# Moving half of the shared expert's tiles behind the routed steps, and attention with the routing in between

## The chip, the cores and the metric

One Trainium2 chip, one core. The metric is device time in microseconds of the program on that core, as a median of runs. Engines are named as in the profile: PE is TensorE, DVE is VectorE, ACT is ScalarE, POOL is GpSimd, SP is SyncE. "us" is microseconds.

## The reference, cut to what matters

For 8 x 512 rows `q` of width 256, with 1024 keys and values of width 256, a shared feed-forward network of hidden width 1024, and 8 experts of the same size, of which each row uses two:

```
xn = layernorm(q)                                     # 4096 rows x 256
scale = xn[:, ::128].reshape(8, 1024)                 # 4 normalized rows of each batch scale its keys
attn = softmax((xn @ k.T) * scale[:, None, :]) @ v
shared = gelu(xn @ Wfc_s + bfc_s) @ Wproj_s + bproj_s
probs = softmax(xn @ Wr);  p, i = top_k(probs, 2);  p = p / sum(p)
routed = sum over the two experts e of p_e * (gelu(xn @ Wfc[e] + bfc[e]) @ Wproj[e] + bproj[e])
out = q + attn + shared + routed
```

## The kernel before

Rows are worked in 16 tiles of 256 (two sub-tiles of 128). Every float32 operand of a matmul is split into a high and a low float16 part, and each product is three matmuls (high x high, high x low, low x high). Four stages follow one another.

*Shared stage*, tiles 0 to 15. `front_a` and `front_b` on DVE compute the statistics of tile i+1, its normalized rows `xn`, their split `x_split`, and the routing of tile i: logits to the two best experts (`top_f`), a mask, ranks, and the slots `pos_i`. POOL computes `rstd` (L647), splits expert weights' low halves (`split_w_lo`, L654) and scatters the rows into `slots_x` (L662). ACT runs the gelu (L736, L742) and scales and rounds expert weights (`split_w_hi`, L723, L727). PE transposes `x_split`, runs `router`, `rank`, `up` (first layer, L1258) and `down` (second layer, L1272) of the shared network; a round on PE is up of tile i, down of tile i-1 and router of tile i+1. SP stores the split weights to `wpack`, the transposed tile to `xt_d`, and the shared result to `shared_y`. Sixteen weight jobs are spread over the rounds, one each.

*Tables and keys.* DVE turns the experts' counts into tables of steps; keys are transposed.

*Routed stage*, 40 steps: 31 of 256 slots and 9 of 128, each with its expert's weights loaded from `wpack`; results go to `slots_y`.

*Attention*, 32 units of 128 queries. For unit u, PE transposes the probabilities (`transpose_probs`, L1375), computes the scores of unit u+2 (`scores`, L1364) and the product with the values (`values`, L1388). DVE takes the low part of the probabilities (`p_lo`, L1141), scales scores and takes their maximum (`scale_scores`, L1128), negates it (L1132) and adds the result up. ACT takes the high part (`p_hi`, L811) and the exponential (`exp`, L803). POOL gathers the two routed rows of each query (L695) and adds the base (L702). `x`, the shared result and the transposed tile are loaded again.

Each engine works off its own queue strictly in the order of the program; engines wait for one another by semaphores (`wait_ge`).

## Time and profile before

| | |
|---|---|
| median of 3 runs | 848.38 us (846.88 to 849.79) |
| profiled execution | span 850.1 us, from its first to its last instruction; no time of its own is listed for it beside the span |
| shared stage with tables and keys | 0 to 255 us |
| routed steps | 255 to 650 us |
| attention | 642 to 850 us |
| busy | PE 93%, DVE 58%, ACT 52%, POOL 30% |

A row of the timeline has the start, the duration, the engine, the line, the operation, the tile written and the tile read, and in brackets how long the engine idled before it and who ended that. A row in which "x24" stands merges 24 instructions. Busy shares of PE count overlapping matmuls once.

### The profile page before, as it was taken

Reading aid. Unit: us, or ns where it says so; the run is one execution under the profiler, and the core shown is the slowest. Engines: PE = TensorE matmul, PEld = TensorE weight load, DVE = VectorE, ACT = ScalarE, POOL = GpSimd, SP = SyncE. Lnnn points to the kernel's source line nnn. Section 1 sums busy time; section 2 is a strip of 40 time slices with the busy share of each in tenths; the row PEclk is TensorE's granted clock in tenths of the full one; section 3 lists DMA queues with packets and bytes.
Section 4 is the critical chain, followed back from the end, with each engine's and each line's share of the span. In section 5 each row is a group of like instructions: output and inputs, shape, how many; then the busy total and the mean of one; then the engine's idle time right before and its main releaser. Section 6 shows DMA issues by size and latency. Waiting matters only on the chain.

```text
span 850.1 us, 22445 instructions
## 1 busy us (share of the span) xinstructions
PE 788.4 (93%) x7222; PEld 665.5 (78%) x7222; DVE 492.5 (58%) x1179; ACT 441.9 (52%) x845; POOL 255.3 (30%) x294
## 2 busy tenths in 40 slices
PE   4879788979688999999999999999999999999996
PEld 3668676868477999999999999999987777777775
DVE  6698878787862434344633333333334666666665
ACT  5966666666514654655655555554443434343432
POOL 5666767676720000000000000000001444544444
PEclk9999999999889999999999999999999999999999
DMA  8567686758758543245554545363534444545543
GB/s 269 169 210 269 203 279 201 281 196 285 271 195 279 168 155 114 78 126 156 202 170 134 176 122 200 112 208 112 196 112 139 137 149 149 154 135 156 154 126 106
DMA packets 88714, 149.85 MB, mean 176 GB/s; under 512 B 14216, under 2 KB 70736, under 8 KB 82272
## 3 DMA queue, kind: packets, MB, share of 16 engines
q1 hardware_dynamic: 81952, 132.03, 47.7%
q0 software_dynamic: 6144, 16.79, 6.3%
q10 hardware_dynamic: 576, 0.52, 0.2%
q8 instruction: 21, 0.34, 0.2%
q14 instruction: 21, 0.17, 0.1%
HBM read 100.87 MB, written 48.43 MB: 176 GB/s over the span
## 4 chain that ended last, share of the span: by engine, by line
PE 70%; DMA 9%; issue 6%; DVE 6%; POOL 6%; SPq 2%; DVEq 0%; POOLq 0%
PE ps_y L1272 23%; PE ps_h L1258 22%; PE ps_h L1364 10%; PE ps_y L1388 9%; DMA x_in<-in_L_attn_q_dram 6%; POOL slots_x L662 4%; PE ps_t L1375 3%; PE ps_t L1213 2%; POOL w_split L654 2%; DMA w_pj<-wpack 1%; DVE xn L897 1%; DVE top_f L870 1%; DMA wpack<-w_split 1%; DMA b_rows<-in_L_ffn_bfc_s_dram 1%; POOL rstd L647 1%
## 5 line engine op out<-in xcount | busy, mean ns | idle before, releaser
L928 DVE TENSOR_TENSOR h_split<-h,h_split 128x512 f16<-128x512 f32 (+1 forms) x224 | 142.3, 647 | 142.9 <-ACT h_split L742 140.9
L736 ACT ACTIVATE h<-ps_h,b_fc 128x256 f32<-128x256 f32 (+1 forms) x320 | 125.8, 444 | 181.6 <-PE ps_h L1258 181.6
L1272 PE MATMUL ps_y<-w_pj,h_split 128*128 128x256 f16 x1704 | 194.2, 274 | 2.0 <-DMA w_pj<-wpack 2.0
L1258 PE MATMUL ps_h<-x_t,w_fc 128*128 128x256 f16 (+1 forms) x1920 | 193.1, 261 | 1.6 <-DVE x_t L839 1.6
L1258 PEld LDWEIGHTS ps_h<-x_t,w_fc 128*128 128x128 f16 x1920 | 170.3, 98 | 18.9 <-issue 1.9
L1272 PEld LDWEIGHTS ps_y<-w_pj,h_split 128*128 128x128 f16 x1704 | 165.9, 98 | 21.7 <-issue 2.2
L742 ACT CAST h_split<-h 128x512 f16<-128x512 f32 (+1 forms) x224 | 130.8, 584 | 11.1 <-ACT h L736 1.8
L691 POOL COPY pos_u<-y_row_all 128x2 int32 (+1 forms) x32 | 5.9, 183 | 411.1 <-DMA slots_y<-y_sb 411.1
L1258 PE MATMUL ps_h<-x_t,w_shared 128*128 128x256 f16 x768 | 100.1, 293 | 0.0
L803 ACT ACTIVATE prob<-prob,neg_max 128x1024 f32<-128x1024 f32 x32 | 36.9, 1153 | 115.2 <-DVE neg_max L1132 115.2
L662 POOL DMA_INDIRECT slots_x<-x_split,pos_i x64 | 76.1, 1189 | 68.5 <-DVE pos_all L923 53.9
L1272 PE MATMUL ps_y<-w_shared,h_split 128*128 128x256 f16 x768 | 94.0, 282 | 0.0
L1388 PE MATMUL ps_y<-v_split,p_t 128*128 128x256 f16 x768 | 89.1, 273 | 0.8 <-DVE p_t L1141 0.8
L1364 PE MATMUL ps_h<-k_t,q_t 128*128 128x512 f16 x384 | 87.9, 379 | 0.0
L1258 PEld LDWEIGHTS ps_h<-x_t,w_shared 128*128 128x128 f16 x768 | 77.7, 104 | 12.9
L1388 PEld LDWEIGHTS ps_y<-v_split,p_t 128*128 128x128 f16 x768 | 75.1, 98 | 16.1 <-issue 1.1
L1272 PEld LDWEIGHTS ps_y<-w_shared,h_split 128*128 128x128 f16 x768 | 77.7, 102 | 11.4
L936 DVE SCALAR_TENSOR_TENSOR y_sb<-ps_y,b_pj 128x256 f32<-128x256 f32 x71 | 30.1, 425 | 90.4 <-PE ps_y L1272 90.4
L736 ACT ACTIVATE h<-ps_h,b_t 128x256 f32<-128x256 f32 x128 | 53.5, 469 | 39.4 <-PE ps_h L1258 39.3
L695 POOL DMA_INDIRECT y_rows<-slots_y,pos_u x64 | 63.2, 988 | 31.5 <-POOL gate_u L692 21.0
L1364 PEld LDWEIGHTS ps_h<-k_t,q_t 128*128 128x128 f16 x384 | 37.6, 98 | 38.4
L654 POOL TENSOR_TENSOR w_split<-w_stage,w_split 128x1024 f16<-128x1024 f32 x30 | 63.7, 2127 | 0.3
(144 smaller groups left out, 677.3 us busy)
## 6 DMA issues: line engine op xcount, KB each, us to landing
w_fc<-wpack SPq DMA_DIRECT2D x17, 1024.0 KB, 5.0
w_pj<-wpack SPq DMA_DIRECT2D x17, 1024.0 KB, 5.2
wpack<-w_split SPq DMA_DIRECT2D x15, 1024.0 KB, 8.3
w_stage<-in_L_ffn_Wfc_dram SPq DMA_DIRECT2D x8, 1024.0 KB, 6.2
x_split<-slots_x SPq DMA_DIRECT2D x31, 256.0 KB, 2.8
slots_y<-y_sb SPq DMA_DIRECT2D x31, 256.0 KB, 3.2
w_stage<-in_L_ffn_Wproj_dram SPq DMA_DIRECT2D x7, 1024.0 KB, 6.5
b_pj<-in_L_ffn_bproj_dram SPq DMA_DIRECT2D x40, 128.0 KB, 3.0
```

The lines of the kernel that those rows point to most:

```text
L654: g.tensor_tensor(dst[:, 2048 + at:3072 + at], w_stage[par][:, at:at + 1024], dst[:, at:at + 1024], ALU.subtract).then_inc(s_wlo, 1)
L662: g.indirect_dma_start(slots_x, bass.IndirectOffsetOnAxis(ap=pos_i[par][:, c:c + 1], axis=0), x_split[par][:, a, :], None).then_inc(s_scat ...
L695: g.indirect_dma_start(y_rows[par][:, kk, :], None, slots_y, bass.IndirectOffsetOnAxis(ap=pos_u[par][:, kk:kk + 1], axis=0)).then_inc(s_ga ...
L736: ins = nc.scalar.activation(h32[:, hc, 0:n], ps_h[:, hc * TILE:hc * TILE + n], ACT.Gelu_apprx_tanh, bias=bias[:, hc:hc + 1], scale=1.0 / WS)
L742: nc.scalar.copy(h_split[par][:, 0, 2 * b:2 * b + 2, 0:n], h32[:, 2 * b:2 * b + 2, 0:n]).then_inc(s_hhi, 1)
L803: nc.scalar.activation(prob[par][:, :], prob[par][:, :], ACT.Exp, bias=neg_max[par][:, 0:1], accum_out=row_sum[par][:, 0:1]).then_inc(s_ex ...
L928: ve.tensor_tensor(h_split[par][:, 1, 2 * b:2 * b + 2, 0:n], h32[:, 2 * b:2 * b + 2, 0:n], h_split[par][:, 0, 2 * b:2 * b + 2, 0:n], ALU.s ...
L936: ve.scalar_tensor_tensor(out=y_sb[par][:, a, :], in0=ps_y[a][:, 0:D], scalar=1.0 / WS, in1=bias[:, :], op0=ALU.mult, op1=ALU.add).then_in ...
L1258: ins = mm(ps_h[:, hc * TILE:hc * TILE + cols], wv[:, wl, c, hc * P:(hc + 1) * P], x_t[par][:, xl * DC + c, 0:cols], start=n == 0, stop=n ...
L1272: ins = mm(ps_y[a][:, 0:D], h_split[par][:, xl, c, a * P:(a + 1) * P], wv[:, wl, c, :], start=n == 0, stop=n == 3 * HC - 1)
L1364: ins = mm(ps_h[:, lo:lo + 512], q_t[mpar][:, ql * DC + c, par * P:(par + 1) * P], k_t[:, kl * DC + c, half * 512:(half + 1) * 512], start ...
L1388: ins = mm(ps_y[par][:, 0:D], p_t[par][:, pl, c, :], v_split[:, vl, c, :], start=n == 0, stop=n == 3 * KC - 1)
```

## The change

The order of the stages becomes: shared tiles 0 to 7 with the keys and values prepared among them; all of attention, which takes on the layernorm and routing of tiles 9 to 15 and the routing of tile 8 (one tile every three units, for units 0 to 23), twelve of the sixteen weight jobs (one every two units) and the tables (units 23 to 28); the routed steps; and shared tiles 8 to 15, among which the routed rows are gathered and added. The input rows stay in `acc`, which collects the output, and the transposed normalized rows in `x_t`; `xt_d`, `shared_y`, `q_t` and the base loads go. POOL adds the projection's bias to `acc` for each tile. In the first stage a weight job is spread over two tiles. Router and rank of the later tiles use the idle one of the two banks of the value product. Gathers have four buffers in place of two and read their indices and gates in place.

The diff, cut to its core:

```diff
+NA = 8
+R0 = NA
+S3 = NA + ROUTED
+GATHERS = 4
+X_LOADS = ((0, 1), (1, 1), (2, 2), (4, 4), (8, 4), (12, 4))
...
+        acc = sb("acc", [P, QT, D], f32)
+        x_t = sb("x_t", [P, SHARED, 2 * DC, TILE], f16)
...
+        match_e, past_e = [t[:, 0:QT * TOP * EXPERTS].rearrange("p (t e) -> p t e", e=EXPERTS) for t in scale_b]
+        y_sb = [t[:, 0:SUB * D].rearrange("p (a d) -> p a d", a=SUB) for t in prob]
+        w_fc = w_split
+        w_pj = [t[:, :].bitcast(f16) for t in w_stage]
         k_split = [t[:, :, :, :].rearrange("p h c n -> p (h c n)").rearrange("p (c n) -> p c n", c=KH) for t in p_t]
+        v_stage = y_rows[:, :, :, :].rearrange("p g k d -> p (g k) d")
...
+        def job_of(i):
+            return 2 + i // 2 if i % 2 == 1 and i < NA else None
+        JOB_B = 2 + NA // 2
+        JOBS = 2 + 2 * EXPERTS
...
+            for i in range(1, NA):
+                if i == 1:
+                    load_scale(0)
+                if i == 2:
+                    sp.dma_start(v_stage, rows(v_rows, 0, KEYS)).then_inc(s_kv_in[1], 16)
+                if i == 3:
+                    load_x(4)
+                if i == 4:
+                    load_scale(1)
+                if i == 5:
+                    load_x(5)
+                store_row(i + 1)
+                if i % 2 == 1:
+                    load_job(job_of(i) + 1)
+                else:
+                    store_job(job_of(i - 1))
+            for u in range(QT):
+                k, phase = u // 3, u % 3
+                i = NA + 1 + k
+                if phase == 1 and i < SHARED:
+                    store_row(i)
+                if u % 2 == 0:
+                    m = JOB_B + u // 2
+                    if m <= JOBS:
+                        store_job(m - 1)
+                    if m + 1 < JOBS:
+                        load_job(m + 1)
+                if u % 4 == 2 and u // 4 + 2 < BATCH:
+                    load_scale(u // 4 + 2)
+                if u == 25:
+                    wait_ge(sp, s_table, PAD_ROWS)
+                    for e in range(EXPERTS):
+                        first_pad = sp.value_load(tab_pad[0:1, e:e + 1], min_val=0, max_val=SPARE - P)
+                        sp.dma_start(rows(slots_x, first_pad, P), zeros[:, 0:1, :]).then_inc(s_pad, 16)
...
+            for u in range(QT):
+                wait_ge(sp, s_gated, 2 * u + 2)
+                if u >= NA * SUB:
+                    wait_ge(sp, s_ev, 2 * S3 + u - NA * SUB + 1)
+                sp.dma_start(out_rows[u * P:(u + 1) * P, :], acc[:, u, :]).then_inc(s_out, 16)
+            wait_ge(sp, s_out, 16 * QT)
...
+            def add_bias(i):
+                wait_ge(pool, s_xn, 2 * i + 2)
+                if i == 0:
+                    wait_ge(pool, s_bpj_in, 16)
+                x = acc[:, i * SUB:(i + 1) * SUB, :]
+                g.tensor_tensor(x, x, b_pj_s[:, :].unsqueeze(1).to_broadcast([P, SUB, D]), ALU.add).then_inc(s_bias, 1)
...
+            for i in range(1, NA):
+                inv_std(i + 1)
+                add_bias(i)
+                if job_of(i - 1) is not None:
+                    split_w_lo(job_of(i - 1), 1)
+                scatter(i)
+                if job_of(i) is not None:
+                    split_w_lo(job_of(i), 0)
+            inv_std(NA + 1)
+            split_w_lo(job_of(NA - 1), 1)
+            for u in range(QT):
+                k, phase = u // 3, u % 3
+                i = NA + 1 + k
+                if phase == 1 and i - 1 < SHARED:
+                    add_bias(i - 1)
+                if phase == 2:
+                    if i - 1 < SHARED:
+                        scatter(i - 1)
+                    if i + 1 < SHARED:
+                        inv_std(i + 1)
+                if u % 2 == 0 and JOB_B < JOB_B + u // 2 <= JOBS:
+                    split_w_lo(JOB_B + u // 2 - 1, 0)
+                    split_w_lo(JOB_B + u // 2 - 1, 1)
...
+            for u in range(QT):
+                n = u % GATHERS
+                if u >= GATHERS:
+                    wait_ge(pool, s_gated, 2 * (u - GATHERS) + 2)
+                for kk in range(TOP):
+                    c = u * TOP + kk
+                    g.indirect_dma_start(y_rows[:, n, kk, :], None, slots_y,
+                                         bass.IndirectOffsetOnAxis(ap=y_row_all[:, c:c + 1], axis=0)
+                                         ).then_inc(s_gat[n], 16)
...
+            exp(0)
+            exp(1)
+            for u in range(QT):
+                p_hi(u)
+                if u == 30:
+                    act.wait_ge(s_bfc_in[0], 16)
+                    gelu(R0, 0, b_fc[0], banks=(0, 1))
+                if u + 2 < QT:
+                    exp(u + 2)
+                m = JOB_B + u // 2
+                if m < JOBS:
+                    if u % 2 == 0:
+                        scale_w(m)
+                    else:
+                        split_w_hi(m)
+                if u == 24:
+                    act.wait_ge(s_ra, RA * SHARED)
+                    act.wait_ge(s_warm, 1)
+                    nc.scalar.activation(gap_exp[:, :], gap_all[:, :], ACT.Exp, scale=1.0 / WS).then_inc(s_gexp, 1)
...
+            for u in range(QT):
+                k, phase = u // 3, u % 3
+                i = NA + 1 + k
+                if u >= 1:
+                    finish(u - 1)
+                p_lo(u)
+                if phase == 0 and i < SHARED:
+                    front_b(norm=i)
+                if phase == 1 and i < SHARED:
+                    front_b(split=i)
+                if u + 2 < QT:
+                    scale_scores(u + 2)
+                if phase == 0 and i - 1 < SHARED:
+                    front_a(route=i - 1, bank=side[1 - u % 2])
+                if phase == 1 and i - 1 < SHARED:
+                    front_b(route=i - 1, bank=side[1 - u % 2])
+                if phase == 2 and i < SHARED:
+                    copy_xt(i, bank=side16[1 - u % 2])
+                if phase == 2 and i + 1 < SHARED:
+                    front_a(stat=i + 1)
+                if u == 29:
+                    copy_first(side16[1 - u % 2])
+                if u == 31:
+                    split_h(R0, 0, banks=(0, 1))
+                tables(u)
+            finish(QT - 1)
+            copy_slots(1, 1, n=P)
+            split_h(R0, 0, banks=(2, 3))
...
+            per = QT // (SHARED - NA)
+            for i in range(NA, SHARED):
+                t = S3 + i - NA
+                split_h(t, i % 2)
+                if i == NA:
+                    evict2(ROUTED - 1, 1)
+                else:
+                    evict_shared(i - 1, t - 1)
+                    for u in range((i - NA - 1) * per, (i - NA) * per):
+                        add_routed(u)
+            for u in range(QT - per, QT):
+                add_routed(u)
+            dve.wait_ge(s_gated, 2 * QT)
+            evict_shared(SHARED - 1, S3 + SHARED - 1 - NA)
...
+            for i in range(1, NA):
+                up_shared(i, i, (0, 1, 2))
+                rank(i)
+                up_shared(i, i, (3,))
+                if i >= 4:
+                    transpose_keys(i - 4)
+                down(i - 1, 1 - i % 2, w_shared[1], (0,))
+                tr1(i + 1)
+                down(i - 1, 1 - i % 2, w_shared[1], (1,))
+                if i + 1 < NA:
+                    router(i + 1)
...
+            def side_work(u):
+                k, phase = u // 3, u % 3
+                i = NA + 1 + k
+                bank = side[1 - u % 2]
+                if phase < 2 and i - 1 < SHARED:
+                    if u == 0:
+                        pe.wait_ge(s_ev, 2 * NA)
+                    else:
+                        pe.wait_ge(s_fin, u)
+                if phase == 0 and i - 1 < SHARED:
+                    router(i - 1, bank)
+                if phase == 1 and i - 1 < SHARED:
+                    rank(i - 1, bank)
+                if phase == 2 and i < SHARED:
+                    tr1_side(i, u)
+                if u == 23:
+                    pe.wait_ge(s_fin, u)
+                    pe.wait_ge(s_rb, (SHARED - 1) * RB + 3)
+                    mm(cn_ps, ones_h[:, :], mask_sum[:, :], start=True, stop=True).then_inc(s_count, 1)
+                if u == 29:
+                    tr2_first(u)
...
+            scores(0)
+            down(NA - 1, (NA - 1) % 2, w_shared[1], (0,))
+            scores(1)
+            down(NA - 1, (NA - 1) % 2, w_shared[1], (1,))
+            for u in range(QT):
+                transpose_probs(u)
+                if u + 2 < QT:
+                    scores(u + 2)
+                else:
+                    up2(0, 0, banks=(0, 1) if u == QT - 2 else (2, 3))
+                side_work(u)
+                values(u)
...
+            for i in range(NA, SHARED):
+                t = S3 + i - NA
+                up_shared(i, t)
+                if i == NA:
+                    down2(ROUTED - 1, 1)
                 else:
...
+                    down(t - 1, (t - 1) % 2, w_shared[1])
+            down(S3 + SHARED - 1 - NA, (SHARED - 1) % 2, w_shared[1])
```

## Rows read from the trace of the kernel before

**Rows 1.** The longest waits of PE and of DVE, 0 to 255 us: total, times, longest.

```profile
PE ps_t L1241 <- DVE mask L883: 34.9, 14, 6.4
...
DVE stats L849 <- DMA x_in<-in_L_attn_q_dram: 17.9, 11, 3.7
```

**Rows 2.** Busy us by engine (instructions), granted clock, DMA, in two windows of the shared stage.

```profile
85.00:90.00 5.00, 0.61 (x6) 0.29 (x3) 4.49 (x15) 3.32 (x7) 4.73 (x4) 1.00 0.37 66
90.00:95.00 5.00, 3.90 (x28) 3.04 (x29) 4.69 (x14) 0.96 (x3) 1.45 (x2) 0.66 0.91 333
```

**Rows 3.** Timeline of PE: the up of tile 1 and of tile 15.

```profile
23.63 4.09 PE L1258 MATMUL ps_h<-x_t,w_shared 128*128 128x256 f16 x36
...
225.50 2.78 PE L1258 MATMUL ps_h<-x_t,w_shared 128*128 128x256 f16 x24
```

**Rows 4.** Timeline of PE: first routed up, a full step, the last routed down.

```profile
255.04 5.40 PE L1258 MATMUL ps_h<-x_t,w_fc 128*128 128x256 f16 x48 [0.98 <-DVE x_t L839]
...
615.78 5.40 PE L1272 MATMUL ps_y<-w_pj,h_split 128*128 128x256 f16 x48
...
626.71 5.40 PE L1272 MATMUL ps_y<-w_pj,h_split 128*128 128x256 f16 x48
...
645.01 5.40 PE L1272 MATMUL ps_y<-w_pj,h_split 128*128 128x256 f16 x48
```

**Rows 5.** Busy us by engine in 50 us of attention.

```profile
700.00:750.00 50.00, 50.00 (x367) 36.37 (x365) 34.01 (x77) 18.98 (x33) 24.10 (x43) 1.00 0.50 148
```

**Rows 6.** Timeline of one attention unit, and the last value products.

```profile
829.26 1.04 PE L1375 MATMUL ps_t<-ident_f,prob 128*128 128x128 f32 x8
...
829.90 1.07 ACT L811 CAST p_t<-ps_t 128x512 f16<-128x512 f32 x2
...
830.13 2.75 PE L1364 MATMUL ps_h<-k_t,q_t 128*128 128x512 f16 x12
...
830.52 1.29 DVE L1141 TENSOR_TENSOR p_t<-ps_t,p_t 128x512 f16<-128x512 f32 x2 [0.66 <-ACT p_t L811]
...
833.07 1.22 DVE L1128 CUSTOM_DVE_ANT_0 prob<-ps_h,scale_b 128x1024 f32<-128x1024 f32 x1 [1.26 <-PE ps_h L1364]
...
834.33 0.15 DVE L1132 TENSOR_SCALAR neg_max<-row_max 128x1 f32<-128x1 f32 x1
...
834.60 1.16 ACT L803 ACTIVATE prob<-prob,neg_max 128x1024 f32<-128x1024 f32 x1 [3.63 <-DVE neg_max L1132]
...
835.35 1.04 PE L1375 MATMUL ps_t<-ident_f,prob 128*128 128x128 f32 x8
...
835.66 0.18 ACT L803 ACTIVATION_READ_ACCUMULATOR prob<-prob,neg_max 128x1 f32 x1
...
842.03 2.78 PE L1388 MATMUL ps_y<-v_split,p_t 128*128 128x256 f16 x24 [0.81 <-DVE p_t L1141]
```

**Rows 7.** Timeline of the shared stage: POOL and DVE side by side.

```profile
159.52 2.12 POOL L654 TENSOR_TENSOR w_split<-w_stage,w_split 128x1024 f16<-128x1024 f32 x1
159.57 2.54 DVE L897 TENSOR_SCALAR xn<-x_in,mean_var,rstd 128x256 f32<-128x256 f32 x2 [0.16 <-POOL rstd L647]
...
227.32 6.57 DVE L870 CAST top_f<-top_i 128x4 f32<-128x4 uint32 x1 [0.48 <-DVE top_i L863]
227.57 6.28 POOL L654 TENSOR_TENSOR w_split<-w_stage,w_split 128x1024 f16<-128x1024 f32 x3
```

**Rows 8.** Groups by shape, 100 to 220 us: busy, mean ns, idle before.

```profile
L723 ACT ACTIVATE w_stage<-w_stage 128x2048 f32<-128x2048 f32 x8 | 15.3, 1911 | 18.0 <-DMA w_stage<-in_L_ffn_Wproj_dram 14.6 <-DMA w_stage<-in_L_ffn_Wfc_dram 3.4
...
L662 POOL DMA_INDIRECT slots_x<-x_split,pos_i x32 | 37.8, 1181 | 34.0 <-DVE pos_all L923 26.7 <-issue 7.3
```

**Rows 9.** Two lines of DVE: instructions, duration ns min/median/max.

```profile
L897 DVE TENSOR_SCALAR xn<-x_in,mean_var,rstd x32: 399/409/2256, 6.0 to 218.7; 128x256 f32<-128x256 f32 x32
...
L900 DVE CAST x_split<-xn x16: 426/427/2170, 6.9 to 219.2; 128x512 f16<-128x512 f32 x16
```

**Rows 10.** Groups by shape of POOL in attention.

```profile
L695 POOL DMA_INDIRECT y_rows<-slots_y,pos_u x59 | 58.3, 989 | 28.8 <-POOL gate_u L692 19.0 <-issue 9.9
```

1094 lines of the change are left out of this document (459 added, 635 removed).

## The prediction

> **What bounds the kernel now.** I read the whole-span view first, then the tensor engine's waits, the timeline of one shared tile and of one attention unit, and last the groups of instructions by shape. PE is busy 93% of the span, as the table above has it; what little it idles lies ahead of 255 us. There it waits 34.9 us for the expert mask that DVE computes [rows 1]. The five microseconds from 85 to 90 show why: DVE 4.49 and POOL 4.73 busy, PE 0.61 [rows 2]. A round of the shared stage (up of tile i, down of i-1, router of i+1) takes (225.50 - 23.63) / 14 = 14.42 us [rows 3], while PE's own work in it is about 11.5 us: two times 5.25 for up and down, the rest transposes, router and rank. So the shared stage is DVE's, with ACT and POOL preparing expert weights beside it. The routed steps run at PE's pace, 626.71 - 615.78 = 10.93 us for a full one, of which up and down take 5.25 each and the transposes between 0.44 [rows 4]. Attention too: one unit of 128 queries takes 835.35 - 829.26 = 6.09 us, PE without a gap, and ACT is busy only 18.98 of 50 us [rows 5, 6]. That looks like room for other work; whether it is depends on the order in which each engine's queue takes it.
>
> **The change part by part.** The sum is made in the time of the profiled span, 850.1 us. The timed runs have a median of 848.4, so 1.7 is taken off at the end.
>
> *Head*, to up of tile 1: 23.6 us, as now [rows 3]. The larger x loads stand behind the ones that the first tile needs.
>
> *Seven shared rounds.* Removed: the waits for x (17.9 us over the stage, 1.2 a round [rows 1]), two small DVE copies (0.2), every second weight job, and the stores of x_t and of the shared rows, with their loads in attention; SP and the DMA engines lose work there that nobody on PE waited for. Added: a POOL bias add on each tile, and on DVE the key and value splits and the copies of transposed keys. Today a round's DVE work is 12.1 us (155.90 to 167.97 in the timeline), 2.8 of it waiting for POOL in the way of [rows 7]. Without that and the two copies it is 9.1, so in odd rounds, with 1.2 for the bias add below and up to 0.7 for a key copy, 10.3 to 11.0, and PE's 11.5 plus the 0.45 of key transposes decides: 11.9. In even rounds POOL, straight after rstd, does the bias add and half a weight split. A bias add is 512 elements, half of the 1024 that take 2.12 [rows 7], and a fixed part: 1.2 us. DVE's normalizing waits for both, 3.3 us, for the reason below, and the round comes to 14.0. Round 1 stays near 15, and the value split on DVE costs 1.5 once. Sum: 15 + 3 x 11.9 + 3 x 14.0 + 1.5 = 94.2, say 95 (before: 101). Ends: 82 if PE paces all rounds, 101 if nothing is won. Then down of tile 7 and the first two scores on PE: 5.25 + 5.2 = 10.5.
>
> *Attention, units 0 to 23, with routing and weight jobs.* This is the largest term. On ACT, each unit now queues p_hi(u), exp(u+2), one 2048-wide weight operation, and only then p_hi(u+1). On DVE it is p_lo(u), then the normalize or the x split, then the scaling of scores u+2. These close a ring. From the start of p_hi to the end of p_lo is 831.81 - 829.90 = 1.91. Scaling and negated maximum take 1.41 (833.07 to 834.48), the step to ACT 0.12, exp with the read of its sum 1.24 [rows 6], the weight operation 1.94 (1.91 and a step) [rows 8], and steps between them 0.05. Together that is 6.67 us. Today the same ring without the weight operation is 4.7 and PE's 6.09 hides it. In one unit of three the normalize (two of 0.41 [rows 9]) adds 0.75, in another the x split (0.43 [rows 9], 0.69 for the low half and a settle) adds 1.2: seven of each. So 24 x 6.67 + 7 x 1.95 = 174 us. PE's own work there, 6.09 plus 0.3 for side transposes, router and rank, lies below it, and so does the routing itself, which stands on DVE behind the negated maximum.
>
> *The port.* Where POOL's tensor_tensor runs, DVE's normalize takes 2.54 for a pair instead of 0.8, and with three in a row the four-element cast of top_f took 6.57 us, until the third had ended [rows 7]. The same shows in the spread of the normalize, 399 to 2256 ns, and of the x_split cast, 426 to 2170 [rows 9]. In the new order POOL does both halves of a weight split back to back, 4.3 us, released exactly when ACT ends the split's high half, which is the start of the next even unit's ring. DVE's normalize or x split comes 1.95 into it. Three x splits (units 4, 10, 16) wait 2.45 each. Three normalizes (6, 12, 18) wait 3.55, because the next bias add follows without a gap. Three more (3, 9, 15) wait 3.0, because scatters (four of 1.18 and 0.3 between) and the rstd held that split back into the next unit [rows 8]. That is 27 us, each straight on the ring. So 174 + 27 = 201, with 174 and 201 as the ends of the unknown. In the Trainium skill, the page "SBUF — State Buffer", section "Who interferes with whom", has the rule that GpSimd has only VectorE's second port pair, and that a copy, cast or tensor_scalar in a two-port mode and a GpSimd operation shut each other out for a whole instruction. By that rule the collisions are certain wherever the two overlap, and the 27 us stands; without it the term would be 174. The trace agrees with its 2.54 and 6.57 us.
>
> *Units 24 to 31:* no weight job and no front, PE's pace, 8 x 6.15, plus 1 for the table load at the first gelu: 50. The slot tables stand behind scaling on DVE and fit. Up of routed step 0 takes the place of two scores, which is its own length, 5.2. The loads of slots and weights are issued from unit 28 and land before unit 30 by today's distances. Handing over to routed step 1 (finish, copy, 128 slots) costs 1.2.
>
> *Routed steps:* 650.4 - 255.04 = 395.4 today (the end is the last down, issued at 645.01 [rows 4]). Out of it go the first up and its transposes (5.7), the last down (5.25), one score group (2.65), and about 3.7 at the first step (the page's 2.0 for w_pj, and half clock behind it). That leaves 378.
>
> *Eight shared tiles with gathers:* PE has 8 ups, 8 downs and the last routed down, 17 x 5.25 = 89.3. DVE's splits, evictions and eight adds (2.8 + 0.85 + 3.9) fit in 10.5. POOL needs 2 x (0.99 + 0.30) = 2.57 a unit [rows 10], 10.3 a tile, just under PE's 10.5. But it starts only 14.6 after this stage begins, when the last routed rows are stored. Its last issue is at 14.6 + 32 x 2.57 = 97, data follow 3 later, then adds, eviction and store: 104. So 14.9 us lie behind PE's end, where it is 5.3 now (the last value products run from 842.03 to 844.8 [rows 6]). Ends: 11 and 18.
>
> Sum: 23.6 + 95 + 10.5 + 201 + 50 + 1.2 + 378 + 89.3 + 14.9 = 863.5; less 1.7, 862. What is won (the eight late tiles at 10.5 instead of 14.4, the longest wait of 6.4 us [rows 1], the hand-over at 253) is about 45 us; what is lost (attention +56, tail +9) is more.
>
> **The rivals.** *The collisions mostly miss.* The ring paces attention, but the shifted phases let DVE's two-port operations run beside POOL's idle time: 862 - 27 = 835. For it: each delay moves DVE against POOL. Against it: POOL is released by ACT at a fixed place of the same ring. *No ring.* If the weight operation fitted in ACT's idle time, PE would pace at 6.4: 24 x 6.4 = 154, so 815. For it is ACT's 38% load [rows 5]; against it, the queue order. *The clock.* PE idles 1 to 4.5 us a unit in the ring. After the idle stretch of 85 to 90 us the granted clock was 0.66 over 90 to 95, half speed for most of it [rows 2]. If PE were at its lower level, 1.2 GHz, in 12 of 24 units, a unit would need 12.2 and PE would be the slower: 12 x 4 = +48, 910. It decides once the score and value products no longer fit in what the ring leaves. The Trainium skill's "TensorE: Matmul & The Clock Gate", section "Why this matters for your kernels", warns that idle gaps between bursts of matmuls drop the clock to half; by it the nine long gaps would each cost, by today's rows only some 1.3 each and off the ring. *Gathers above PE's pace.* At the scatters' 1.18 + 0.30 each [rows 8], 32 x 0.39 = 12.5 more in the tail: 875.
>
> **How the numbers follow.** Forecast (ring and collisions) 0.50, own range 848 to 880; collisions miss 0.22; no ring 0.08; clock 0.07; gathers 0.08; other 0.05. About 0.3% is what a measurement of this kernel can tell, 846 to 851: the forecast puts 0.06 there and 0.44 above. Slower: 0.44 + 0.07 + 0.08 + 0.02 = 0.61. Faster: 0.22 + 0.08 + 0.02 = 0.32. Same: 0.07. The range from 828 to 882 leaves out no ring, the clock and part of the others.
>
> **What would show it.** Right: units 0 to 23 some 8.4 us apart and 24 to 31 some 6.1; PE waiting there ahead of the value products for DVE's p_lo, and ACT's p_hi starting directly behind the weight operation; the normalize and the x_split cast above 2 us in attention; POOL's last gather some 97 us after the last stage begins. Wrong: units at 6.4 (no ring), at 7.3 (no collisions), or PE without gaps at a clock of 0.5 to 0.7.

## The result: 0.7% slower

The changed kernel takes 856.18 us (median of 14 runs, 854.72 to 857.73), the kernel before 849.61 beside it (14 runs). The ratio of the two is 1.0072, 95% interval 1.0055 to 1.0088: slower by 6.6 us. The prediction said slower, at 862, in a range of 828 to 882. The direction held and the time lies in the range, but the slowdown is less than half of the 13.6 us forecast, and behind it two large terms were off in opposite directions.

The page of the changed kernel, busy time and slices:

```profile
PE 789.5 (92%) x7222; PEld 666.0 (78%) x7222; DVE 488.9 (57%) x1144; ACT 439.4 (51%) x845; POOL 242.1 (28%) x216
...
PE   4887899988888899999999999999999999999993
...
DVE  6887875777878767634443445333333333335674
...
POOL 5666553454545463000000000000000000017775
```

PE's idle time still lies in the first 40%, now spread over the shared rounds and the attention units, where before it lay in the shared stage alone. The stages, as windows (length, then busy us and instructions of PE, PEld, DVE, ACT, POOL, then granted clock as a share of full speed, DMA share, GB/s): seven shared rounds, units 0 to 23, units 24 to 31, routed steps, late shared tiles with the gathers.

```profile
24.50:128.40 103.90, 88.56 (x851) 75.18 (x847) 86.51 (x241) 58.96 (x96) 63.52 (x52) 0.93 0.43 147
138.80:323.90 185.10, 164.27 (x1220) 115.95 (x1219) 140.83 (x379) 94.38 (x120) 94.91 (x70) 0.94 0.50 169
323.90:373.20 49.30, 49.30 (x387) 37.89 (x386) 30.28 (x83) 25.20 (x45) 4.87 (x3) 1.00 0.38 133
374.50:751.80 377.30, 377.27 (x3800) 342.24 (x3801) 152.77 (x273) 200.46 (x468) 0.00 (x0) 1.00 0.45 147
751.80:854.40 102.60, 89.27 (x818) 79.76 (x816) 57.35 (x115) 44.29 (x96) 63.34 (x64) 0.95 0.44 129
```

Each term of the sum against its stage:

| stage | forecast | measured |
|---|---|---|
| head, to up of tile 1 | 23.6 | 24.5 |
| seven shared rounds | 95 | 103.9 |
| scores 0 and 1, down of tile 7 | 10.5 | 10.4 |
| units 0 to 23 | 201 | 185.1 |
| units 24 to 31 | 50 | 49.3 |
| hand-over | 1.2 | 1.3 |
| routed steps | 378 | 377.3 |
| late shared tiles on PE | 89.3 | 89.3 |
| tail behind PE | 14.9 | 13.3 |
| span | 863.5 | 854.4 |

PE's waits up to 255 us, which answer to [rows 1]:

```profile
PE ps_v L1403 <- DVE p_t L978: 11.2, 7, 1.8
PE ps_t L1289 <- DMA b_rows<-in_L_ffn_bfc_s_dram: 8.6, 1, 8.6
PE ps_t L1244 <- DVE mask L835: 6.8, 3, 3.1
PE ps_t L1197 <- DVE k_t L938: 6.6, 4, 3.8
```

The 34.9 us for the mask have become 6.8, over half as many shared tiles. The wait for b_rows is the start of the program and stood there before too (8.51 us). New are the value products' wait for p_lo (p_t), as said, and a wait that no step of the prediction has: the transposes of the next tile wait for the copy of the *keys* (k_t).

Two attention units between 209 and 229 us, POOL first, then ACT, then DVE:

```profile
211.29 4.20 POOL L607 TENSOR_TENSOR w_split<-w_stage,w_split 128x1024 f16<-128x1024 f32 x2
215.46 1.31 POOL L599 TENSOR_TENSOR acc<-acc,b_pj_s 128x512 f32<-128x512 f32 x1
221.46 4.39 POOL L607 TENSOR_TENSOR w_split<-w_stage,w_split 128x1024 f16<-128x1024 f32 x2 [4.69 <-ACT w_split L683]
...
218.29 1.15 ACT L734 ACTIVATE prob<-prob,neg_max 128x1024 f32<-128x1024 f32 x1 [5.70 <-DVE neg_max L968]
...
219.43 1.88 ACT L683 CAST w_split<-w_stage 128x2048 f16<-128x2048 f32 x1
221.22 1.06 ACT L743 CAST p_t<-ps_t 128x512 f16<-128x512 f32 x2
...
213.34 3.59 DVE L843 TENSOR_SCALAR xn<-acc,mean_var,rstd 128x256 f32<-128x256 f32 x2
216.84 1.21 DVE L964 CUSTOM_DVE_ANT_0 prob<-ps_h,scale_b 128x1024 f32<-128x1024 f32 x1
...
223.97 2.42 DVE L857 TENSOR_TENSOR x_split<-xn,x_split 128x512 f16<-128x512 f32 x1
226.32 1.21 DVE L964 CUSTOM_DVE_ANT_0 prob<-ps_h,scale_b 128x1024 f32<-128x1024 f32 x1
```

The normalize (xn) takes 3.59 us instead of 0.7 while POOL runs its two weight pieces and the bias add without a gap. The low half of the x split, one tensor_tensor with both inputs in SBUF, takes 2.42 instead of 0.69 under the next two pieces. Behind each stands the scale, behind that ACT's exp (idle 5.70 before it), then the weight operation, and p_hi starts directly behind that. PE, in the same stretch:

```profile
222.67 4.45 PE L1403 MATMUL ps_v<-v_split,p_t 128*128 128x256 f16 x24 [1.80 <-DVE p_t L978]
```

It waits 1.80 us (after 0.82 us ahead of the rank products), and the 24 products behind the wait take 4.45 us instead of 2.78: the granted clock over them is 0.62 of full speed, so most of them run at the lower of the two clock levels (1.2 instead of 2.4 GHz). That shows in the window too: 164.27 us busy at clock 0.94.

### The profile page after: what moved, and what is told of

The parts are those of the page before. It is cut to its first block, busy times and chain, and to the rows that moved or that the text cites. A ratio compares the mean times of both kernels' runs of the same rounds, so it can differ in the third digit from the quotient of the medians.

```text
span 854.4 us, 20812 instructions
## 1 busy us (share of the span) xinstructions
PE 789.5 (92%) x7222; PEld 666.0 (78%) x7222; DVE 488.9 (57%) x1144; ACT 439.4 (51%) x845; POOL 242.1 (28%) x216
## 4 chain that ended last, share of the span: by engine, by line
PE 67%; DVE 15%; issue 9%; ACT 4%; POOL 3%; DMA 1%; SPq 0%; DVEq 0%; POOLq 0%; ACTq 0%
PE ps_v L1281 27%; PE ps_h L1261 27%; PE ps_v L1403 5%; PE ps_h L1334 4%; DVE xn L843 4%; DVE prob L964 2%; DVE p_t L978 2%; PE ps_t L1197 2%; PE ps_t L1348 1%; DVE h_split L892 1%; POOL y_rows L665 1%; ACT p_t L743 1%; ACT w_stage L675 1%; POOL slots_x L616 1%; ACT w_split L683 1%
## 5 line engine op out<-in xcount | busy, mean ns | idle before, releaser
L1261 PE MATMUL ps_h<-x_t,w_split 128*128 128x256 f16 (+1 forms) x1920 | 193.3, 261 | 1.0 <-DVE x_t L1073 1.0
L1281 PE MATMUL ps_v<-w_stage,h_split 128*128 128x256 f16 x1704 | 192.6, 273 | 0.0
L665 POOL DMA_INDIRECT y_rows<-slots_y,y_row_all x64 | 63.3, 990 | 454.7 <-DMA slots_y<-prob 435.5
L1261 PEld LDWEIGHTS ps_h<-x_t,w_split 128*128 128x128 f16 x1920 | 170.4, 98 | 18.2 <-issue 1.1
L1281 PEld LDWEIGHTS ps_v<-w_stage,h_split 128*128 128x128 f16 x1704 | 165.1, 98 | 18.4
L1403 PE MATMUL ps_v<-v_split,p_t 128*128 128x256 f16 x768 | 98.5, 290 | 16.2 <-DVE p_t L978 16.2
L1403 PEld LDWEIGHTS ps_v<-v_split,p_t 128*128 128x128 f16 x768 | 78.0, 104 | 31.7 <-issue 17.9
L1281 PE MATMUL ps_v<-w_shared,h_split 128*128 128x256 f16 x768 | 90.5, 278 | 0.0
L1334 PE MATMUL ps_h<-k_t,x_t 128*128 128x512 f16 x384 | 88.1, 379 | 0.0
L1261 PEld LDWEIGHTS ps_h<-x_t,w_shared 128*128 128x128 f16 x768 | 76.4, 101 | 10.8
L1281 PEld LDWEIGHTS ps_v<-w_shared,h_split 128*128 128x128 f16 x768 | 76.3, 100 | 10.3
L607 POOL TENSOR_TENSOR w_split<-w_stage,w_split 128x1024 f16<-128x1024 f32 x32 | 68.4, 2152 | 20.6 <-ACT w_split L683 20.5
```

The costliest lines, as they stand in the source:

```text
L607: g.tensor_tensor(dst[:, 2048 + at:3072 + at], w_stage[par][:, at:at + 1024], dst[:, at:at + 1024], ALU.subtract).then_inc(s_wlo, 1)
L665: g.indirect_dma_start(y_rows[:, n, kk, :], None, slots_y, bass.IndirectOffsetOnAxis(ap=y_row_all[:, c:c + 1], axis=0)).then_inc(s_gat[n], 16)
L1261: ins = mm(ps_h[:, hc * TILE:hc * TILE + cols], wv[:, wl, c, hc * P:(hc + 1) * P], x[:, xl * DC + c, 0:cols], start=n == 0, stop=n == 3 * ...
L1281: ins = mm(ps_y[a][:, :], h_split[par][:, xl, c, a * P:(a + 1) * P], wv[:, wl, c, :], start=n == 0, stop=n == 3 * HC - 1)
L1334: ins = mm(ps_h[:, lo:lo + 512], x_t[:, i, ql * DC + c, par * P:(par + 1) * P], k_t[:, kl * DC + c, half * 512:(half + 1) * 512], start=n ...
L1403: ins = mm(ps_y[par][:, :], p_t[par][:, pl, c, :], v_split[:, vl, c, :], start=n == 0, stop=n == 3 * KC - 1)
```

## The experiments

Every kernel starts from the changed one. "Units" is the time from the transposes of unit 0 to those of unit 24 in the trace; 185.1 in the changed kernel. Ratios are to the kernel before, with their 95% intervals.

**What makes the units long.** Four kernels that leave work out. The edit of the first, in POOL's attention loop (the others shrink their operation in the same way):

```diff
-                    split_w_lo(JOB_B + u // 2 - 1, 0)
-                    split_w_lo(JOB_B + u // 2 - 1, 1)
+                    split_w_lo(JOB_B + u // 2 - 1, 0, n=8)
+                    split_w_lo(JOB_B + u // 2 - 1, 1, n=8)
```

*e1_no_pieces*

> Leaves out: GpSimd's low-half split of the experts' weights inside the attention units (each 128x1024 piece becomes 128x8), so those low halves are stale. Everything else of the changed kernel (units 0 to 23 in 185.1 us, whole 856.2 us) stays. Theory A, the blocked VectorE: the long units (10.1 to 10.8 us instead of 6.3) are long because a normalize or a split half stands blocked until GpSimd's pieces are done; without the pieces units 0 to 23 take about 160 us and the whole about 832. Theory B, the ring through ScalarE with its 1.94 us weight operation (the 6.67 us a unit of the prediction, 174 us): 174 us, whole about 845. Theory C, the order on VectorE alone makes the units long: no change, 185 us, 856.

*e2_no_bias*

> Leaves out: nearly all of GpSimd's addition of the projection bias to tiles 8 to 14 inside the attention units (two rows of 256 columns become two of 8). Theory A with the bias as part of the block: it runs 1.26 us right behind the first pair of pieces, so each of the blocked normalizes ends about 1.3 us earlier in the seven tiles at most: units 0 to 23 in 178 to 185 us, the middle 181, whole 852. Theory B and C: no change, 185 us, 856.

*e3_no_port*

> Leaves out both GpSimd's weight pieces and its bias addition in the attention units; ScalarE's weight operations stay. Theory A: VectorE is never blocked by a long GpSimd operation, units 0 to 23 take 154 to 160 us (TensorE's own 6.4 us a unit, as units 24 to 31 at 6.16 show from above), whole about 829. Theory B, the ring: 24 x 6.67 + 7 x 1.95 = 174 us, whole about 845.

*e4_no_act*

> Leaves out ScalarE's scaling and high-half split of the experts' weights in the attention units (128x2048 becomes 128x8); GpSimd's pieces stay at full size. Theory A: the blocks on VectorE stay, and only what of ScalarE's queue stands behind them goes: units 0 to 23 in 178 to 185 us, whole 849 to 856. Theory B, the ring: each unit 1.94 us shorter where the ring binds, and 24 x 4.73 is under TensorE's pace, so 154 + what of the 27 us of blocks is left, 165 to 175 us, whole 836 to 846.

| kernel | units, us | whole, us | ratio |
|---|---|---|---|
| e1, no pieces on POOL | 163.2 | 833.84 | 0.9806 (0.9764 to 0.9848) |
| e2, no bias add | 181.2 | 853.08 | 1.0036 (1.0011 to 1.0061) |
| e3, neither | 161.9 | 832.63 | 0.9785 (0.9743 to 0.9828) |
| e4, no weight operation on ACT | 164.6 | 835.48 | 0.9826 (0.9782 to 0.9871) |

Theory C (order on DVE alone) falls at once: e1 and e3 leave that order as it is. Theory A, the blocks, is worth 185.1 - 161.9 = 23.2 us. The groups of DVE in attention show the blocks themselves; the normalize, the changed kernel first, e3 behind it:

```profile
L843 DVE TENSOR_SCALAR xn<-acc,mean_var,rstd 128x256 f32<-128x256 f32 x14 | 22.5, 1647 | 0.0
```

```profile
L843 DVE TENSOR_SCALAR xn<-acc,mean_var,rstd 128x256 f32<-128x256 f32 x14 | 6.6, 516 | 0.0
```

With the two halves of the split and two small routing operations (exp_all, chosen), the five groups are busy 39.6 us in the changed kernel and 17.2 in e3. So DVE stood blocked for 22.4 us in attention and the units became 23.2 longer: the blocks cost about their full length. Counted on PE, the 23.2 us are 12.8 us of idle time and 10.4 us of products at the lower clock behind it; how much the blocks would cost at a steady clock, no run shows.

But e4 was to bring nearly nothing by theory A and brought 20.5, with DVE still blocked for 20.4 us by the same five groups (and for 7.0 more on the mask). The two theories are not rivals. A block costs in full when it stands on a ring that is as long as PE's unit, and the ring costs little without the blocks. Take either away and 20 to 23 us go; the parts don't add. What remains for PE alone can be read from the window of units 0 to 23 in e3:

```profile
138.53:300.41 161.88, 153.88 (x1220) 111.64 (x1219) 116.88 (x379) 94.24 (x120) 43.75 (x70) 1.00 0.58 195
```

PE is busy 153.88 of 161.88 at full clock (164.27 at 0.94 in the changed kernel, the same 1220 instructions), so 154 us is its own work, as the "no ring" rival had it. And here the ring can be read undisturbed. DVE's scale in four successive units of e3:

```profile
218.47 1.22 DVE L964 CUSTOM_DVE_ANT_0 prob<-ps_h,scale_b 128x1024 f32<-128x1024 f32 x1
...
225.31 1.22 DVE L964 CUSTOM_DVE_ANT_0 prob<-ps_h,scale_b 128x1024 f32<-128x1024 f32 x1
...
232.64 1.22 DVE L964 CUSTOM_DVE_ANT_0 prob<-ps_h,scale_b 128x1024 f32<-128x1024 f32 x1
...
238.83 1.21 DVE L964 CUSTOM_DVE_ANT_0 prob<-ps_h,scale_b 128x1024 f32<-128x1024 f32 x1
```

Between them 6.84, 7.33 and 6.19: with the normalize, with the x split, with neither. The start of the normalize, at 224.67, is 0.64 ahead of the second scale. So the ring itself is 6.2 us, the normalize adds 0.64 and the split 1.13. The prediction had 6.67, 0.75 and 1.2.

**Where the block stands, and where the weight operation.** All work is done in these three.

```diff
 # e6, on DVE
+                if u + 2 < QT:
+                    scale_scores(u + 2)
                 if phase == 0 and i < SHARED:
                     front_b(norm=i)
                 if phase == 1 and i < SHARED:
                     front_b(split=i)
-                if u + 2 < QT:
-                    scale_scores(u + 2)
 # e9, on ACT (e10 has both)
                 p_hi(u)
...
-                if u + 2 < QT:
-                    exp(u + 2)
                 m = JOB_B + u // 2
                 if m < JOBS:
...
+                if u + 2 < QT:
+                    exp(u + 2)
```

*e6_scale_first*

> All work is done; in each attention unit VectorE scales the scores of two units on ahead of the normalize or the split of x, instead of behind it. Theory R, what costs is that the blocked operation stands on the ring through VectorE's scale and ScalarE's exp: now the block lies beside the exp and the weight operation (3 us), so the ring of about 6.2 us sets the pace again: units 0 to 23 in 158 to 168 us, whole 830 to 840. Rival P, a blocked normalize delays p_lo of the next unit just as much: 180 to 187 us, whole 851 to 858.

Units 172.3, whole 844.10, ratio 0.9937 (0.9915 to 0.9959). Between the two theories and nearer to R: most of the block is off the ring, but units 4, 10 and 16 take 11.9 to 12.2 us, where PE waits for the add that ends the unit before (L987). The blocks have moved on: in unit 4 that add stands behind the normalize (1.97 us) and behind two small routing operations that now meet POOL's next pieces, and take 0.15 and 0.17 us in e3:

```profile
165.80 2.08 DVE L833 TENSOR_TENSOR gap_all<-top_v 128x2 f32<-128x2 f32 x1
167.99 1.99 DVE L835 TENSOR_TENSOR mask<-chosen 128x16 f16<-128x16 f32 x1
```

*e9_w_first*

> All work is done; in each attention unit ScalarE does its weight operation (1.9 us) ahead of the exp of two units on, in the 2.2 to 3.3 us for which it waits there for VectorE's neg_max, instead of behind it. Theory R: the ring loses the 1.9 us and falls to 4.3 us, below TensorE's 6.3, as when the weight operations were left out (units 0 to 23 in 164.6 us, whole 835.5): 160 to 168 us, whole 832 to 838. Rival S: it is ScalarE's load, not its place, that made the difference: 180 to 187 us, whole 851 to 858. Rival T: the pieces on GpSimd start earlier behind the earlier high half and meet p_lo or the scale instead of the normalize: 170 to 180 us.

Units 171.2, whole 842.08, ratio 0.9906 (0.9869 to 0.9943). The weight operation's place costs, not ACT's load (rival S falls: the load is unchanged). But only 13.9 us came of the 20.5 that leaving it out gave. 171.2 lies in the range of rival T, but not for its reason: no p_lo takes more than 0.69 us and no scale more than 1.23. ACT now also waits for weights at this place (4.39 us at 213.20) with the exp behind it in the queue, and units 24 to 31 took 51.7 instead of 49.3.

*e10_w_scale*

> All work is done; both reorders of the attention units together: ScalarE's weight operation ahead of the exp and VectorE's scale ahead of the normalize or split of x. Theory R, they take away the same thing (the ring that a blocked operation stands on), so they do not add: units 0 to 23 in 166 to 171 us (alone they gave 172.4 and 171.2), whole 838 to 842, and the units 4, 10, 16 stay above 10 us, since there about 10 us of GpSimd's bias and pieces in one go block VectorE's small routing operations too. Rival Q, the two gains add (12.7 and 13.9 us): units 0 to 23 in 156 to 160 us, whole about 829.

Units 165.9, whole 841.26, ratio 0.9908 (0.9880 to 0.9936). The gains overlap, as theory R has it (19.2 together, 12.7 and 13.9 alone), but units 24 to 31 take 53.3, 4.0 more than before. The profiled execution is 3.1 us shorter than that of e9; the medians of four runs each, which spread over 6.2 and 2.8 us, do not tell the two apart. What makes the late units longer is one more block (e9 has it too, 4.70 us). A table operation on DVE, eight elements long, takes 0.15 us in the changed kernel, and here it meets POOL's last two pieces, the add and p_lo of the next unit queued behind it:

```profile
301.96 4.69 DVE L1016 TENSOR_TENSOR tab_pad<-cnt,region 1x8 int32<-1x8 f32 x1
...
302.41 4.21 POOL L607 TENSOR_TENSOR w_split<-w_stage,w_split 128x1024 f16<-128x1024 f32 x2
```

ACT's waits over attention show what came up; the second and fourth lines are weight loads:

```profile
ACT prob L734 <- DVE neg_max L968: 55.0, 25, 6.1
ACT w_stage L675 <- DMA w_stage<-in_L_ffn_Wproj_dram: 18.3, 3, 6.9
ACT p_t L743 <- PE ps_t L1348: 11.9, 25, 1.7
ACT w_stage L675 <- DMA w_stage<-in_L_ffn_Wfc_dram: 6.4, 1, 6.4
```

The first three of the four late loads fall in units 4, 10 and 16 (170.2, 212.5 and 255.0 us). And the blocks moved on rather than away. POOL's two pieces, bias and two pieces again run without a gap, and what stands blocked on DVE behind the scale, beside the normalize, are now small routing operations:

```profile
L824 DVE CAST exp_all<-top_i 128x4 f32<-128x4 uint32 x8 | 7.6, 951 | 0.9 <-DVE top_i L816 0.2
L830 DVE TENSOR_TENSOR chosen<-exp_all,iota_e 128x32 f32<-128x32 f32 x8 | 6.9, 868 | 0.8
```

These took 170 and 192 ns each in the changed kernel. By the same five groups DVE still stands blocked for 18.3 us, now mostly off the ring. How much of the length of units 4, 10 and 16 (9.1 to 10.8 us) is the late load's and how much the block's, this run doesn't tell.

**POOL's pieces placed by hand.** e14 has both reorders of e10, and in POOL's attention loop:

```diff
                 if phase == 1 and i - 1 < SHARED:
+                    wait_ge(pool, s_pt, 2 * u + 1)
                     add_bias(i - 1)
+                if 2 <= u < 2 * (JOBS - JOB_B) + 2:
+                    wait_ge(pool, s_plo, 2 * u + 1)
+                    split_w_lo(JOB_B + u // 2 - 1, u % 2)
...
-                if u % 2 == 0 and JOB_B < JOB_B + u // 2 <= JOBS:
-                    split_w_lo(JOB_B + u // 2 - 1, 0)
-                    split_w_lo(JOB_B + u // 2 - 1, 1)
```

*e14_pieces*

> All work is done; the two reorders, and GpSimd's work in the attention units placed by hand: one 128x1024 piece a unit instead of two in every second one, each released by VectorE's first p_lo of the unit (so that it lies beside p_lo and the scale, which read PSUM), the bias released by the unit's transposes. Theory A, what is left above TensorE's own pace is VectorE's operations on SBUF blocked by GpSimd: units 0 to 23 in 154 to 159 us, whole 825 to 831, the normalize mostly near 0.7 us instead of 3.4. Rival V, p_lo and the scale are blocked by the pieces just as well: units 0 to 23 in 165 to 175 us, whole 838 to 846, with p_lo or the scale longer than 1.3 us. Rival W, the later pieces make the next weight load late and ScalarE waits for w_stage: 160 to 170 us.

Units 180.8, whole 850.13, ratio 1.0004 (0.9980 to 1.0027). The blocks are fewer, 11.6 us by the five groups (22.4 in the changed kernel, 18.3 in e10), not gone: four of the seven normalizes take 0.7 to 1.0 us, one 1.6, two still 3.5 and 3.8. p_lo (1.29) and the scale (1.23) run beside the pieces at full speed, so rival V falls. Yet the units are 14.9 us longer than in e10 and nearly as long as in the changed kernel, because rival W is far larger than I put it. A job's second piece ends one unit later, the load into the same w_stage buffer waits for it behind a store, and ACT, whose weight operation is ahead of the exp, waits 60.9 us in all for w_stage (46.8 and 14.1), up to 8.6 us at a time. In e10 it was 24.7 us up to 330 us, in the changed kernel there is no such wait. One of them:

```profile
204.70 1.92 ACT L675 ACTIVATE w_stage<-w_stage 128x2048 f32<-128x2048 f32 x1 [4.29 <-DMA w_stage<-in_L_ffn_Wproj_dram]
```

**The keys in the shared rounds.**

```diff
 # PE (DVE likewise: copy_keys between front_a and front_b)
             for i in range(1, NA):
+                if i >= 4:
+                    transpose_keys(i - 4)
                 up_shared(i, i, (0, 1, 2))
                 rank(i)
                 up_shared(i, i, (3,))
-                if i >= 4:
-                    transpose_keys(i - 4)
```

*e5_keys_first*

> All work is done; only the place of the key blocks in shared rounds 4 to 7 changes: TensorE transposes them ahead of the round's up products (instead of behind them), and VectorE copies them out ahead of the normalize (instead of behind the third split of h). Theory K, the keys share the transposes' bank and their copy sits late in VectorE's queue: TensorE's waits for k_t (6.6 us over the seven rounds; 3.8 us in round 4) go, and with them most of the half-clock stretch behind each long one (products of 4.4 and 4.1 us instead of 2.8 in rounds 4 and 6); the seven rounds take 93 to 96 us instead of 103.9, the whole 845 to 848. Rival L, the normalize blocked by GpSimd makes everything on VectorE late in rounds 4 and 6: the wait for k_t only turns into a wait for x_split, rounds 101 to 104 us, whole 853 to 856.

Whole 846.55, ratio 0.9960 (0.9940 to 0.9980): theory K. The waits for k_t are gone. Rounds 4 to 7 in windows, the changed kernel and then e5:

```profile
64.08:128.40 64.32, 52.17 (x499) 44.33 (x496) 51.67 (x139) 32.84 (x54) 37.28 (x31) 0.92 0.35 123
```

```profile
62.92:117.42 54.50, 47.63 (x498) 41.69 (x495) 49.71 (x139) 31.62 (x54) 36.60 (x30) 1.00 0.42 145
```

9.8 us less, 4.5 of it PE's own busy time: the clock is 1.00 instead of 0.92. Of its idle time, 6.6 us for k_t have become 3.1 for x_split and x_t (3.5 less), and the wait for the mask fell from 5.6 to 3.8. The last is not the keys' own: the low half of the value split on DVE, at the end of round 5, stood blocked behind POOL's piece in the changed kernel (4.53 us) and missed it in e5 (2.28). The cause of the rest shows in one pair of lines of the changed kernel, round 4, where the transposes wait and the down products behind them run at a granted clock of 0.63:

```profile
79.09 0.71 PE L1197 MATMUL ps_t<-ident_h,x_split 128*128 128x128 f16 x8 [3.81 <-DVE k_t L938]
79.60 4.38 PE L1281 MATMUL ps_v<-w_shared,h_split 128*128 128x256 f16 x24
```

And the same transposes in e5:

```profile
74.70 0.62 PE L1197 MATMUL ps_t<-ident_h,x_split 128*128 128x128 f16 x8 [1.04 <-DVE x_split L857]
75.16 2.78 PE L1281 MATMUL ps_v<-w_shared,h_split 128*128 128x256 f16 x24
```

Rival L has its share: a wait for the x split takes the place, but of 1.04 us instead of 3.81. From up of tile 1 to the first scores e5 takes 94.1 us.

**The tail.**

```diff
 # e7, on PE (DVE likewise: evict2 between two split_h)
                 if i == NA:
+                    up_shared(i, t, (0, 1))
                     down2(ROUTED - 1, 1)
+                    up_shared(i, t, (2, 3))
 # e13, on DVE in addition
...
+                    split_h(t, i % 2, banks=(0, 1))
+                    add_routed(u)
+                    split_h(t, i % 2, banks=(2,))
+                    add_routed(u + 1)
+                    split_h(t, i % 2, banks=(3,))
                     evict_shared(i - 1, t - 1)
-                    for u in range((i - NA - 1) * per, (i - NA) * per):
-                        add_routed(u)
+                    add_routed(u + 2)
+                    add_routed(u + 3)
```

*e7_tail*

> All work is done; the last routed down products are issued between the two halves of the first late up, instead of behind it, and VectorE evicts them between its splits of h. Theory G, the tail behind TensorE's end is GpSimd's gathers at 2.58 us a unit from their late start (14.1 us after the last stage begins): they start about 2.6 us earlier and so does the end: 853.5, and the last gather still comes some 82.5 us behind the first. Rival U: TensorE waits for the last split of h (it has half an up's time less cover) and gives the gain back: 856, with a new wait ahead of the last routed down.

*e13_adds*

> All work is done; the earlier last routed down of the kernel before it, and VectorE's adds of the gathered rows spread over the late shared tiles (two between the splits of h, two behind the evictions) instead of four in a row. Theory G2, the earlier start was lost because GpSimd then waited for one of its four buffers (5.4 us for the adds instead of 3.0, and one more 0.3 us step): with the adds spread it does not wait, the last gather comes about 82 us behind the first and 2.5 us earlier than in the changed kernel, whole 853 to 854. Rival U2, the adds between the splits delay TensorE's downs, or gather and data are bound elsewhere: 856 or more.

e7: 856.36, ratio 1.0081 (1.0052 to 1.0110), no gain. The first gather came at 763.04 instead of 765.97, the last at 847.90 instead of 847.56. PE lost nothing (rival U falls); the 2.9 us went on POOL. Its 64 gathers took 1.5 us more in sum, and its wait for a free buffer grew from 3.0 (first line, the changed kernel) to 5.4 (e7):

```profile
POOL y_rows L665 <- DVE acc L1166: 3.0, 10, 0.3
```

```profile
POOL y_rows L665 <- DVE acc L1166: 5.4, 12, 1.4
```

With the adds spread (e13) that wait is 2.4. The tail behind PE is 12.5 us instead of 13.3, and the whole 855.55, ratio 1.0077 (1.0062 to 1.0091). Against the 856.18 of the changed kernel that is not more than the measurement can tell. A gather now took 1.04 us on average instead of 0.99, which gives back 3.0 us over the 64: theory G2 is right on the wait and wrong on the gain.

**The causes together.** e17 joins the keys, both reorders and the tail's edits. e16 takes the keys, the scale first, POOL's placed pieces and the tail's edits, leaves ACT's weight operation behind the exp, and has one more edit on SP:

```diff
+                    if m + 1 < JOBS:
+                        load_job(m + 1)
                     if m <= JOBS:
                         store_job(m - 1)
-                    if m + 1 < JOBS:
-                        load_job(m + 1)
```

*e17_all_order*

> All work is done. Only orders inside queues differ from the changed kernel, no releases: the keys first, ScalarE's weight operation ahead of the exp, VectorE's scale ahead of normalize and split, and the tail's two edits. Theory K and R, the parts lie in different stages and add: 10.7 us in the rounds, 19.2 less 4.1 in the attention units (185.1 to 165.9 before unit 24, 49.4 to 53.5 behind it), about 1 in the tail: whole 829 to 832. Rival: a kernel that is faster in one stage meets later weight loads or scales in the next, and the sum is 5 us or more short: 834 to 838.

*e16_all_spread*

> All work is done. Together: the keys first in rounds 4 to 7, VectorE's scale ahead of its normalize and split, one GpSimd piece a unit beside p_lo and the scale, SyncE's next weight load ahead of the store that waits on the same pieces, ScalarE's weight operation left behind the exp, and the tail's two edits. Theory A: with the blocks gone (normalize near 0.9 us, as in the last run with spread pieces) and w_stage in time, TensorE's own pace is all that is left: units 0 to 23 in 154 to 160 us, rounds 92 to 94 us, tail about 12 us behind TensorE's end: whole 818 to 826. Rival W2, the double buffer of w_stage is what costs when a job's pieces lie in two units, whatever the order of the transfers: units 165 to 182 us, whole 828 to 846, with ScalarE waiting for w_stage.

e17: 829.89, ratio 0.9746 (0.9676 to 0.9817), in the forecast of 829 to 832. The parts of different stages add. e16: 823.98, ratio 0.9678 (0.9608 to 0.9748), the fastest of all, 3.2% faster than the kernel before and 32 us faster than the changed one. Its page and its units 0 to 23:

```profile
PE 774.3 (94%) x7222; PEld 658.6 (80%) x7222; DVE 479.2 (58%) x1144; ACT 438.8 (53%) x845; POOL 244.7 (30%) x216
```

```profile
129.60:292.00 162.40, 153.84 (x1220) 111.22 (x1218) 133.49 (x379) 94.34 (x120) 91.94 (x67) 1.00 0.55 182
```

ACT's waits for w_stage fell from 60.9 us to 0.6, so rival W2 falls: the double buffer sets no floor. Two edits stand behind this, the load ahead of the store and ACT's weight operation back behind the exp, and no run separates them. The units, at 162.4, are still above the 154 to 160 expected, though the whole is as expected. Six of them take 6.9 to 8.3 us instead of 6.5, and in five of the six PE waits for L987. A line of e16 shows why:

```profile
195.43 3.39 DVE L843 TENSOR_SCALAR xn<-acc,mean_var,rstd 128x256 f32<-128x256 f32 x2
```

In the unit with the normalize POOL's piece comes late, behind the scatters and rstd, and the bias add follows at its end (2.13 at 195.23, 1.30 at 197.37): the block is back at full length (15.9 us in all by the five groups), though off the ring, where such a unit is 1.4 us longer for a block of 2.7.

## Why the prediction was right in direction and wrong in size

The step that failed is the term for attention, 201 us, of which 185.1 came; most of the difference is the ring, 6.67 us a unit, which is 6.2. The step for the seven shared rounds failed too and hid part of that.

*Attention, the ring: the mechanism right, the term mis-sized.* "These close a ring ... Together that is 6.67 us" was summed from durations, 1.91 + 1.41 + 0.12 + 1.24 + 1.94 + 0.05. From start to start the e3 trace has 1.45 from scale to exp, 1.15 from exp to the weight operation, 1.79 from there to p_hi and 1.81 from there to what follows p_lo: 6.20. At three places of the ring a record overlaps the next one on its own engine by 0.08 or 0.09 us, which a sum of durations counts twice; the rest are steps that were added between operations and are not there, and slightly shorter operations. 24 x 0.47 + 7 x 0.18 = 12.5: the 174 became 161.9. This is the larger failed term. The ring of 6.2 is just below PE's 6.28 in a unit without extra work, so the ring and "no ring" lay closer than I thought.

*The port: right, and near its size.* 27 was said, 23.2 measured (185.1 less 161.9). Three x splits were blocked, as said, and seven normalizes instead of six. The normalize above takes 3.59 us, 2.9 of it block (3.0 to 3.55 said), the x split 2.1 more than its own (2.45 said). In the Trainium skill, "SBUF — State Buffer", section "Who interferes with whom", the rule is that a DVE operation with two SBUF inputs also shuts out, and is shut out by, GpSimd's reads. The trace agrees: the two-input low half of the split, begun 0.44 us into POOL's second piece, took 2.42 us. Its cast met only the end of the first piece and took 0.83 instead of 0.42, so the sign "the x_split cast above 2 us" did not show. The rival "collisions mostly miss" is wrong. The reason given against it holds: POOL is released at a fixed place of the ring.

*What I had not seen there.* I added ring and blocks as independent terms. e4 shows that they aren't: without the weight operation 20.4 us of blocks cost about 10 us above PE's own 154, where 22.4 cost 23.2.

*Seven shared rounds: the step failed.* "PE's 11.5 plus the 0.45 of key transposes decides" for odd rounds and "the round comes to 14.0" for even ones counted the key copies as 0.7 us of DVE's time. It didn't ask who waits for them. The keys are transposed into the bank that the next tile's transposes need, and the copy stood behind the normalize and three splits of h. Rounds 4 and 6 took 19.9 and 19.0 us, 9.8 us of rounds 4 to 7 went with e5, and nearly half of that was the clock behind the waits. What is left, 94.1, meets the 95 of the sum, but partly by luck. In e5 the even rounds take 14.7, 15.7 and 15.6 where 14.0 was said: in rounds 4 and 6 PE waits 2.0 and 1.8 us for the mask, ahead of which DVE's cast to `exp_all` takes 2.82 and 1.55 us instead of 0.17, while POOL scatters and splits weights. The four odd rounds make up for it, 48.2 in all where 52.2 was said with the value split. That split was put at 1.5 us and took 4.53 in the changed kernel.

*The clock* as a rival for the whole (12 of 24 units at the lower level) did not come. But the lower clock is a part of the forecast's own case: clock 0.94 over the units, 10.4 us more busy time for the same instructions than in e3. I had priced the long gaps at 1.3 us each, off the ring; one of them cost 4.45 - 2.78 = 1.67.

*Units 24 to 31, hand-over, routed steps, late tiles on PE:* right to within 1 us each. *The tail:* 14.9 said, 13.3 found; the last gather comes 96.7 us into the stage (847.56 + 0.94 - 751.8), as said, and the last adds land sooner behind it. e7 adds that an earlier start alone does not shorten it.

So -15.9 in attention, +8.9 in the rounds, +0.9 in the head, -1.6 in the tail and -1.4 elsewhere: -9.1 us in the span. In the time it is only 5.8 (862 against 856.18): the 1.7 us between span and time were taken off, while the profiled execution of the changed kernel has a span of 854.4 and a time of 856.11. The other 1.2 us of the difference between 13.6 and 6.6 come from the kernel before, 849.61 in its 14 runs and 848.38 in the three that the prediction had.

## What to carry to other kernels

Before you move work into idle time, write down the ring of each engine's queue from start to start, not by durations, and ask where a blocked operation would stand on it: blocks of 20 to 22 us cost 23 us where the ring was as long as PE's unit and about 10 where it was shorter, and a new order inside two queues (19.2 us of the units) was worth nearly as much as leaving ScalarE's work out (20.5). A blocked operation that is moved off one ring can meet the next pieces elsewhere, as the eight-element table operation did. A helper that shares a buffer (here a PSUM bank, there a staging buffer) is not priced by its own duration but by what stands ahead of it in its queue and by who needs the buffer next. Where one stage is spread or started earlier, look at what refills its buffers: e14 and e7 each gave their gain back there.

## What was unexpected of the hardware

POOL's gathers of the same size became slower where DVE's adds were spread among them or the last routed rows came earlier: 1.013 us on average in e7, 1.037 in e13, 1.026 in e16, 1.048 in e17. In the kernels that leave this stage as it is, the average is 0.990 (the changed kernel) to 1.004 (e10). The adds have two SBUF inputs, so the shared port may be the cause, but no run separates this from the number of transfers in flight. It stays open.
